# Summing bias rows earlier on GpSimd, in another scratch tile, and the second normalisation's power ahead of la's low part

## What was changed

Two of the four products and the first sum go ahead of the first power on GpSimd, one product and sum ahead of the second power, the last pair behind it. The scratch tile of the products is `prod` in place of `y[2]`, and ScalarE's wait for `vq` ahead of writing `y[2]` is dropped. The power of LN2's first pair stands ahead of la's low part. VectorE's `bias_product` (the dot product of bq and bk, which `query_bias` needs too) moves from behind `l0_round(3)` to between the third pair of weights' low parts and `l0_affine(0)`.

```diff
             def bias_rows(k):
 
                 pool.wait_ge(d_wk[k], 16)
-                to = vq if k == 0 else y[2]
+                to = vq if k == 0 else prod
                 own.need(own.n)
                 own.mark(nc.gpsimd.tensor_scalar(to[:], wk[:, k, :], V("bq")[:, k:k + 1], 1.0, ALU.mult, ALU.mult))
 
             def add_bias_rows(k):
                 own.need(own.n)
-                ins = nc.gpsimd.tensor_tensor(vq[:], vq[:], y[2][:], ALU.add)
+                ins = nc.gpsimd.tensor_tensor(vq[:], vq[:], prod[:], ALU.add)
                 ins.then_inc(S["vq_ready"], 1) if k == KT - 1 else own.mark(ins)
...
             nc.gpsimd.tensor_tensor(bk_l[:], bk_rows, bk_h[:].bitcast(F32), ALU.subtract).then_inc(S["bkbc"], 1)
+            bias_rows(0)
+            bias_rows(1)
+            add_bias_rows(1)
             inverse_root(LN1, TPB)
             ctx_integers(0)
             ctx_integers(1)
+            bias_rows(2)
+            add_bias_rows(2)
             inverse_root(LN1 + TPB, TPB)
-            bias_rows(0)
-            for k in range(1, KT):
-                bias_rows(k)
-                add_bias_rows(k)
+            bias_rows(3)
+            add_bias_rows(3)
+            inverse_root(LN2, TPB)
             low("la_hi", 1, "la_lo", la_l[:], la[:], la_h[:])
-            inverse_root(LN2, TPB)
             wT_low(0)
...
                 act.wait_ge(S["nb_ready"], YT[ln] + t + 1)
-                if ln == LN2 and t == 2:
-                    act.wait_ge(S["vq_ready"], 1)
...
             l0_stats(0)
             weights_low(2)
+            bias_product()
             dve.wait_ge(S["consts"], 1)
             l0_affine(0)
...
             l0_round(3)
-            bias_product()
             row_bias(LN2, 0)
```

## The program it belongs to

```python
x = x + fake_quant(layernorm(x)) @ fake_quant(ctx)                  # LN1
x = x + ffn_with_routed_lora(layernorm(x))                          # LN2: x @ weight.T + lora experts, gated
x = x + softmax((LN(x) @ Wq.T + bq) @ (ctx @ Wk.T + bk).T * s) @ ctx  # LN3
x = x + layernorm(x) @ W.T + bias + lora                            # LN4
```

## Baseline

| what | value |
|---|---|
| time, median of 3 runs | 123.85 us (123.44 to 125.37) |
| the profiled execution's own time | 123.48 us |
| its span | 121.7 us |
| busy share: PE, PEld, DVE, ACT, POOL | 90%, 75%, 60%, 55%, 64% |
| the chain that ended last: PE, POOL, ACT, DMA | 62%, 11%, 7%, 6% |
| of it the lines of `vq` and bias rows, L327 and L323 | 3% and 2% |
| eight transposes of `y` for LN2, first pair, at 32.70 us | 1.97 us |
| eight transposes of `y` for LN2, second pair, at 46.12 us | 0.87 us |

### Its profile

How to read it: one execution, slowest core, us unless ns; L and a number is a source line. 1 busy time by engine, 2 the same in 40 slices (tenths; PEclk the granted TensorE clock), 3 DMA queues, 4 the chain that set the end, 5 groups by cost and what they waited for, 6 DMA issues and landing times.

```text
span 121.7 us, 1802 instructions
## 1 busy us (share of the span) xinstructions
PE 109.4 (90%) x623; PEld 91.1 (75%) x625; DVE 73.0 (60%) x213; ACT 66.5 (55%) x123; POOL 77.3 (64%) x78
## 2 busy tenths in 40 slices
PE   5999986963699999999996996899999999999991
PEld 5987863543496889977784896998888888888890
DVE  0459789992555974538696710843425687687431
ACT  4435797291597348637657565749937332444100
POOL 3231453989388688499958529999999943455000
PEclk9999999999558999999999999999999999999999
DMA  2899999970990000020000000000000000000242
GB/s 94 237 322 359 421 411 416 410 302 8 307 380 3 0 8 0 12 74 0 0 0 0 5 0 3 0 3 5 0 0 0 0 0 0 0 0 5 86 172 86
DMA packets 4185, 12.57 MB, mean 103 GB/s; under 512 B 592, under 2 KB 848, under 8 KB 3664
## 3 DMA queue, kind: packets, MB, share of 16 engines
q1 hardware_dynamic: 4176, 12.45, 27.2%
HBM read 11.40 MB, written 1.05 MB: 102 GB/s over the span
## 4 chain that ended last, share of the span: by engine, by line
PE 62%; POOL 11%; ACT 7%; DMA 6%; SPq 4%; issue 4%; DVE 4%; POOLq 0%; DVEq 0%; ACTq 0%
PE bank L962 12%; PE bank L964 12%; PE bank L963 12%; DMA ctx<-in_ctx 6%; PE bank L1041 4%; PE bank L1094 3%; POOL vq L327 3%; ACT y L473 3%; POOL y L323 2%; ACT cu L451 2%; PE bank L1057 2%; PE bank L1119 2%; POOL rstd L315 2%; PE bank L1056 2%; PE bank L1060 2%
## 5 line engine op out<-in xcount | busy, mean ns | idle before, releaser
L315 POOL TENSOR_TENSOR rstd<-ve,mhalf 128x2 f32<-128x2 f32 (+2 forms) x11 | 8.5, 769 | 20.5 <-DVE ve L687 12.1
L752 DVE TENSOR_TENSOR yT_l<-bank,yT_h 128x512 fp32r<-128x512 f32 x12 | 8.0, 689 | 14.0 <-ACT yT_h L491 14.0
L473 ACT ACTIVATE y<-res,nb,rstd 128x512 f32<-128x512 f32 x12 | 9.4, 812 | 10.9 <-DVE nb L747 10.9
L339 POOL TENSOR_TENSOR cT_l<-cT,cT_h 128x512 fp32r<-128x512 f32 x8 | 10.2, 1305 | 0.0
L339 POOL TENSOR_TENSOR ctx_l<-ctx,ctx_h 128x512 fp32r<-128x512 f32 x8 | 10.1, 1302 | 0.0
L491 ACT CAST yT_h<-bank 128x512 fp32r<-128x512 f32 x12 | 6.7, 584 | 6.0 <-PE bank L1041 5.9
L1041 PE MATMUL bank<-ident,y 128*128 128x128 f32 x48 | 7.7, 300 | 2.1 <-ACT y L473 2.1
L1119 PE MATMUL bank<-yT_h,m_h 128*128 128x256 f32 x32 | 8.2, 290 | 1.2 <-ACT yT_h L491 1.2
L1041 PEld LDWEIGHTS bank<-ident,y 128*128 128x128 f32 x48 | 6.2, 154 | 3.8 <-ACT y L473 3.2
L673 DVE BATCH_NORM_STATS2 st<-res 128x6 f32<-128x512 f32 x12 | 8.1, 687 | 0.2
L1120 PE MATMUL bank<-yT_h,m_l 128*128 128x256 f32 x32 | 8.0, 283 | 0.0
(11 more groups left out here) (180 smaller groups left out, 346.5 us busy)
## 6 DMA issues: line engine op xcount, KB each, us to landing
ctx<-in_ctx SPq DMA_DIRECT2D x4, 512.0 KB, 9.0
cT<-in_ctxT SPq DMA_DIRECT2D x2, 1024.0 KB, 6.5
wq<-in_wq SPq DMA_DIRECT2D x4, 256.0 KB, 5.7
wk<-in_wk SPq DMA_DIRECT2D x4, 256.0 KB, 6.1
x<-in_x SPq DMA_DIRECT2D x2, 512.0 KB, 7.7
wT<-in_wT SPq DMA_DIRECT2D x1, 1024.0 KB, 12.2
w1T<-in_w1T SPq DMA_DIRECT2D x1, 1024.0 KB, 17.1
out<-res SPq DMA_DIRECT2D x3, 256.0 KB, 2.0
```

The lines of the kernel that those rows point to most:

```text
L315: nc.gpsimd.tensor_tensor(rstd[:, i:i + n], ve[:, i:i + n], mhalf[:, 0:n], ALU.pow)\
L339: nc.gpsimd.tensor_tensor(lo, raw, hi.bitcast(F32), ALU.subtract).then_inc(S[lo_sem], 1)
L473: nc.scalar.activation(y[t][:], res[:, t, :], ACT.Identity, bias=nb[:, YT[ln] + t:YT[ln] + t + 1], scale=rstd[:, ln + t:ln + t + 1]).then_ ...
L752: tt(yT_l[:, :, t, :], bank[t][:].rearrange("p (k t) -> p k t", k=KT), yT_h[:, :, t, :].bitcast(F32), ALU.subtract).then_inc(S["yT_lo"], 1)
```

## Timing with the edit

Faster: a run takes 3.7% less time than it did.

The changed kernel takes 118.99 us (median), the kernel before in the same comparison 123.64 us: a ratio of 0.9631, with a 95% interval of 0.9586 to 0.9675. That is 4.65 us less. The profiled execution took 118.96 us with a span of 117.2 us (before: 121.7).

The account below looks back on a forecast made before the run. It took GpSimd to bound the kernel from 26 to 32 us. Sum: 123.85 - 3.9 (earlier y) - 0.6 (clock) = 119.4 us, expected between 118.2 and 120.8; faster by over 2% at 0.93.

Parts of the forecast that it names:

- y starts 3.9 us earlier: Second normalisation: vq ready before 26.4 us, power from 26.55 to 27.25 us, y at 27.9 us after ctx, 3.9 us earlier.
- All of it reaches the end: Behind y: transposes, casts and first layer move along, their weights long landed, so the 3.9 us reach the end.
- The clock adds 0.6 us: From 30 to 36 us: if the clock holds, transposes and first layer shorten until GpSimd's cq limits, some 0.6 us more.
- The early holes take the bias rows: GpSimd before the first two powers: about 3.1 us into 4.50, ending near 10.3; about 2.2 into 2.12, second power 0.1 later.
- The danger that I named for the other side: Early GpSimd rows slow VectorE's low parts and statistics; first powers late, TensorE pauses, clock falls earlier: 124.5 us.
- VectorE's moved product: Bias product early on VectorE, where it waited for the first power anyway (about 0.7 us); nb then written at once.

## Looking back

### Why the prediction was right

**The cause.** The change wins because it frees two things at once, both of which GpSimd and VectorE delivered late: `y` for ScalarE and TensorE, and `vq` with `bdot` for TensorE's `query_bias`, which stands ahead of the transposes of `y`. `y` now starts at 28.11 instead of 31.83 us, and `query_bias` at 26.45 instead of 29.45 us. Each alone is worth little: with `y` early and `vq` late the kernel kept 0.9973 of the time (interval 0.9945 to 1.0001), since the transposes began at 32.68 us as before (32.70); with `vq` early and the power late, it took 122.2 to 122.4 us where the kernel before took 123.1, and that gain is no more than the 1.16 us by which `y` still started earlier. Together they gave 4.65 us (a ratio of 0.9631). The wait of ScalarE for `vq` that the change drops carries none of it: the kernel before wrote `y[2]` at 44.38 us, 15 us after `vq` was complete.

**y starts 3.9 us earlier.** I forecast 27.9 us, when ScalarE is through with ctx; it was 28.11, without any wait. The whole first part of the kernel runs 0.2 us later in that trace, since ctx landed later by about that much (ScalarE's first use of it 14.02 against 13.75 us), so the forecast of 3.9 us stands, and 3.72 us of it show on the trace's own axis. It was close: the power took 1.00 us and not the 0.70 us that I gave it, and `nb` began at 27.86 us, with ScalarE free at 28.10 us.

**All of it reaches the end.** The span from the main product to the end is 79.96 us after and 79.91 us before. With la's low part put ahead of the power again in the changed kernel, `y` and the main product both came 0.36 us later. The chain behind `y` has no slack.

**The clock adds 0.6 us.** The direction was right and the size a little low. From `y` to the main product the kernel before took 9.96 us and the changed one 9.13: 0.83 us. In a kernel with `vq` early and `y` late, where TensorE waited 3.82 us for `y`, that stretch was 9.83 us with the clock at 5 tenths in two slices; with 60 idle matmuls in that wait the clock stayed full and the stretch was 9.13 us, which is just that of the changed kernel. So 0.70 us are shown to be the clock's in these traces; the whole times, two and four of them on two chips, don't confirm the size. The rest of the 0.83 us, 0.13 us, is the difference between the two kernels with a fallen clock (9.96 against 9.83 us). Nearly all of it lies in the last four matmuls of the first layer, 0.90 against 0.78 us, over which the mean granted clock was 0.69 and 0.82 of full, so it seems to be the clock's too.

**The early holes take the bias rows.** The fit was much closer than I said. I had the first sum end near 10.3 us, ahead of a power that is needed at 11.72. It ended at 11.97 us, and the power began at 11.92, some 0.1 us behind its input; the kernel before has the same step (0.08 us). One reason is that the vectors landed later (bk_h began at 6.03 instead of 5.11 us); the other that the first product took 1.65 us and not 0.69, beside low parts on VectorE. The danger that I named for the other side, early rows that slow VectorE's low parts, hardly shows here: one low part grew from 0.69 to 1.44 us, but mostly beside bk_l (6.73 to 8.09 us), which the change didn't touch. With the bias product put back, a low part beside the second early product did take 1.13 us. The changed kernel lost nothing by the close fit, as the root was done at 13.09 us and VectorE read it only at 13.34 us.

**VectorE's moved product.** I gave this step no price, and took it for a matter of under a microsecond. It was worth far more: put back behind the last rounding, it took 1.52 us instead of 0.15, because GpSimd's la_l (27.89 to 29.59 us) ran beside it, and the kernel took 120.7 to 122.1 us. It is the change of GpSimd's order that brought la_l to this place; in the kernel before, the product took 0.57 us and held nothing up, as `nb` waited for the root until 31.58 us. So the sum came out right with a term missing that only the whole of the change kept at zero. By contrast the move of the power ahead of la_l, which the change names in its title, is worth only 0.4 to 0.5 us on the traces once the bias rows are gone.

### What to carry to other kernels

When one engine is late with two results, look in the order of their reader for which is asked first, and move both: an early `y` behind a late `vq` gained little (a ratio of 0.9973), and an early `vq` ahead of a late `y` nothing beyond what `y` itself gained. Price an engine's wait by what follows at the lower clock too; here some 0.7 us of the 4.5 us on the traces came from it. And when a long elementwise operation is moved on GpSimd, look at what VectorE runs at its new place: even a 128x4 product waited here for nearly the whole of it (1.52 of 1.70 us).

### What the runs showed of the hardware

The wait of VectorE for GpSimd was the surprise. Moved early, the 128x4 product ran 0.15 us; put back, it began 0.2 us behind la_l and ended with it, 1.52 us later. The Trainium skill, page "SBUF — State Buffer", section "Who interferes with whom", states: "A DVE instruction with two SBUF inputs contends with a GpSimd instruction that reads SBUF". The same page of the Trainium skill has, in its section "Summary: rules for kernel authors", the second of the two to issue fully blocked until the first is through. The trace of the put-back product agrees: 28.09 + 1.52 = 29.61 us, and la_l ends at 29.59 us. The trace of the kernel before agrees too: there the product ended at 27.49 + 0.57 = 28.06 us, and GpSimd's last product for `vq` at 26.86 + 1.18 = 28.04 us (lines of POOL and DVE below). The early product, which has two inputs as well, began at 13.04 us, when the first power was as good as over (11.92 + 1.17 = 13.09 us), and had no such wait.

```profile
26.86 1.18 POOL L323 TENSOR_SCALAR y<-wk,vecs 128x512 f32<-128x512 f32 x1 [0.17 <-POOL vq L327]
...
27.49 0.57 DVE L667 TENSOR_TENSOR bqk<-vecs 128x4 f32<-128x4 f32 x1
```

The clock fell after quite different histories: after a wait of 3.06 us for `vq` followed by one of 1.13 us for `y`, after a single one of 3.82 us, and also, with the first of these filled by matmuls, in an execution with waits of 0.35 and 1.49 us; in four other executions of that same kernel the mean granted clock was at full. It held with waits of 0.81, 0.56 and 0.25 us in the changed kernel.
